# A residual convolution and Fourier layer on eight cores: all transposes of a chunk together, and one cast on GpSimd

## The edit

The diff changes three things. TensorE does all 32 transposes of a chunk, then both halves of the convolution of a chunk two later, then the pass along w of the chunk just transposed. For that the second pair of transposes gets PSUM banks of its own, and the result of the pass along w is copied out for every chunk instead of every fourth. The cast of partitions 96 to 127 into `q_upper` moves from VectorE to GpSimd, from the fifth chunk on. One VectorE cast (`q_lower`, every fourth chunk) gets another order of its elements.

```diff
+        def turn_bank(t, pair):
+            return (0 if t == T - 1 else 4) + 2 * pair
+        def w_out(t):
+            c0 = (256 + 128 * (t - (T - 2))) if t >= T - 2 else 512 + 384
+            return ps[1][:, 1024 + c0:1024 + c0 + 128]
...
# GpSimd
+                if t > FILL:
+                    pool.wait_ge(upper_rows_moved, t - FILL)
                 nc.gpsimd.tensor_scalar(scaled_buf[:, t % 2], xslot(t % XS), qtab[:, 0:1],
                                         qtab[:, 1:2], ALU.add, ALU.mult).then_inc(scaled, 1)
+                pool.wait_ge(scaled, t + 1)
+                pool.wait_ge(conv_half_done, 2 * t - 5)
+                rounded, g0 = scaled_buf[:, t % 2].rearrange("p (g w) -> p g w", g=4), 4 * (t % 4)
+                groups = 4 if g0 < 12 else 3
+                nc.gpsimd.tensor_copy(q_upper[96:128, g0 + 1:g0 + 1 + groups, 2:2 + HW],
+                                      rounded[96:128, 0:groups]).then_inc(upper_rows_moved, 1)
...
# ScalarE
+            for i in range(3, T + 3):
+                if i < T - 1 and i % 4 in (0, 3):
                     wrapped(i)
+                if i >= 4:
                     turned(i - 4, 0)
+                    turned(i - 4, 1)
                     if i - 4 < T - 2:
                         squared(i - 4)
+                        w_copied(i - 4)
...
# VectorE, quantise(t)
-                if g0 < 12:
-                    nc.vector.tensor_copy(q_upper[96:128, g0 + 1:g0 + 5, inner], rounded[96:128])
-                else:
-                    nc.vector.tensor_copy(q_upper[96:128, 13:16, inner], rounded[96:128, 0:3])
+                if t < FILL:
+                    groups = 4 if g0 < 12 else 3
+                    nc.vector.tensor_copy(q_upper[96:128, g0 + 1:g0 + 1 + groups, inner], rounded[96:128, 0:groups])
...
-                    last = nc.vector.tensor_copy(q_lower[0:32, 0:3, inner], rounded[0:32, 1:4])
+                    last = nc.vector.tensor_copy(
+                        q_lower[0:32, 0:3, inner].rearrange("p g (s w) -> p s g w", s=2),
+                        rounded[0:32, 1:4].rearrange("p g (s w) -> p s g w", s=2))
...
# TensorE
             def conv(t, h):
                 pe.wait_ge(quantised_done, t + 1 + h)
+                if t >= FILL and h == 0:
+                    pe.wait_ge(upper_rows_moved, t - FILL + 1)
...
+                if 0 < t < T - 1:
+                    pe.wait_ge(x1_transposed_copied, 2 * t - 1 + pair)
+                    if pair:
+                        pe.wait_ge(w_transform_copied, t)
...
+            for i in range(2, T + 2):
+                if i >= 4:
                     turn_x1(i - 4, 0)
                     turn_x1(i - 4, 1)
+                conv(i - 2, 0)
+                conv(i - 2, 1)
+                if i >= 4:
+                    along_w1(i - 4)
```

More of the change, by code:

```diff
@@ L117, in build, with halves_of @@
         square_scrap = area[:, 2 * q_size + 3 * FC:2 * q_size + 3 * FC + FC // 2].bitcast(BF16)
-        def halves_of(k):
+        def turn_bank(t, pair):
+            return (0 if t == T - 1 else 4) + 2 * pair
+        def halves_of(t, pair):
+            k = turn_bank(t, pair)
             c0 = 512 * (k % 4)
             return ps[k // 4][:, c0:c0 + 1024].rearrange("p (k s m) -> p k s m", k=2, m=64)
+        def w_out(t):
+            c0 = (256 + 128 * (t - (T - 2))) if t >= T - 2 else 512 + 384
+            return ps[1][:, 1024 + c0:1024 + c0 + 128]
         def turned_halves(t, pair):
@@ L214, in build @@
         scaled = sem("scaled")
+        wrapped_rows = sem("wrapped_rows")
         own_rows_done = sem("own_rows_done")
-        wrapped_rows = sem("wrapped_rows")
+        upper_rows_moved = sem("upper_rows_moved")
         quantised_done = sem("quantised_done")
@@ L446, in turned @@
                     act.wait_ge(w_transform_done, t - 1)
-                act.activation(turned_halves(t, pair), halves_of(4), ACT.Copy).then_inc(x1_transposed_copied, 1)
+                act.activation(turned_halves(t, pair), halves_of(t, pair), ACT.Copy).then_inc(x1_transposed_copied, 1)
             def squared(t):
@@ L457, in w_copied @@
                 act.wait_ge(w_transform_done, t + 1)
-                act.activation(rows_buf[:, (t - 3) * 128:(t + 1) * 128], bank(6), ACT.Copy).then_inc(
-                    w_transform_copied, 1)
+                act.activation(rows_buf[:, t * 128:(t + 1) * 128], w_out(t), ACT.Copy).then_inc(w_transform_copied, 1)
             def rows_copied(n):
@@ L491, in _ @@
                                scale=qtab[:, 1:2]).then_inc(scaled, 1)
-            for i in range(T + 20):
-                j = i - (T + 5)
-                if 3 <= i < T - 1 and i % 4 in (0, 3):
+            for i in range(3, T + 3):
+                if i < T - 1 and i % 4 in (0, 3):
                     wrapped(i)
-                if 6 <= i and i - 6 < T - 1 and (i - 6) % 4 == 3:
-                    w_copied(i - 6)
-                if 4 <= i and i - 4 < T:
+                if i >= 4:
                     turned(i - 4, 0)
+                    turned(i - 4, 1)
                     if i - 4 < T - 2:
                         squared(i - 4)
[L503 to L514, removed]
+                        w_copied(i - 4)
+            turned(T - 1, 1)
+            squared(T - 2)
+            for n in range(0, 8, 2):
+                rows_copied(n)
+            squared(T - 1)
+            root()
+            spectrum()
             def mixed_copy(n):
@@ L742, in rows_copied, with last_turned @@
                                           w_transform_turned_copied_vector, 1)
[L745 to L748, removed]
+            def last_turned():
+                dve.wait_ge(x1_transposed, 2 * T - 1)
+                dve.wait_ge(w_transform_done, T - 2)
+                nc.vector.tensor_copy(turned_halves(T - 1, 0), halves_of(T - 1, 0)).then_inc(last_x1_turned_vector, 1)
             def last_w_copied():
                 dve.wait_ge(w_transform_done, T)
-                nc.vector.tensor_copy(rows_buf[:, (T - 4) * 128:T * 128], bank(6)).then_inc(
+                nc.vector.tensor_copy(rows_buf[:, (T - 2) * 128:T * 128], ps[1][:, 1024 + 256:1024 + 512]).then_inc(
                     last_w_transform_copied_vector, 1)
@@ L759, in h_copied @@
                 nc.vector.tensor_copy(modes_buf, bank(7)).then_inc(h_transform_copied, 1)
[L762 to L772, removed]
+            for i in range(T + 3):
+                if i >= 3:
                     combine(i - 3, 0)
@@ L778, in _ @@
                     nc.vector.memset(q_lower[0:32, 15, 2:2 + HW], 0.0).then_inc(quantised_done, 1)
[L779 to L784, removed]
+            last_turned()
+            last_w_copied()
+            for n in range(1, 8, 2):
+                rows_copied(n)
+            h_copied()
+            sums()
+            variance()
+            spectrum()
             def mixed_copy(n):
@@ L900, in conv, with turn_x1 @@
                 last.then_inc(conv_half_done, 1)
-            def turn_x1(t, v):
-                if v == 0:
+            def turn_x1(t, pair):
+                if pair == 0:
                     pe.wait_ge(x1_half_done, 2 * t + 2)
[L906 to L921, removed]
@@ L924, in along_w1 @@
-            def along_w1(t):
[L925 to L929, removed]
+                if 0 < t < T - 1:
+                    pe.wait_ge(x1_transposed_copied, 2 * t - 1 + pair)
+                    if pair:
+                        pe.wait_ge(w_transform_copied, t)
@@ new lines, in turn_x1 @@
+                for v in (2 * pair, 2 * pair + 1):
+                    for g in range(4):
+                        for k in range(2):
+                            c0 = 256 * (v % 2) + 64 * g
+                            last = nc.tensor.transpose(bank(turn_bank(t, pair) + k)[:, c0:c0 + 64],
+                                                       xslot(t % XS)[64 * k:64 * k + 64,
+                                                                     g * HW + 128 * v:g * HW + 128 * v + 128],
+                                                       id_s[64 * k:64 * k + 64, 64 * k:64 * k + 64])
@@ L930, in along_w1 @@
+                last.then_inc(x1_transposed, 1)
+            def along_w1(t):
+                pe.wait_ge(x1_transposed_copied, min(2 * t + 2, 2 * T - 1))
+                if t == T - 1:
+                    pe.wait_ge(last_x1_turned_vector, 1)
                 for v in range(4):
                     for g in range(4):
-                        last = mm(ps[1][32 * g:32 * g + 32, 1024 + 128 * (t % 4):1024 + 128 * (t % 4) + 128],
-                                  ew_s[:, 32 * v:32 * v + 32], x1_turned[:, t % 2, v, 128 * g:128 * g + 128],
-                                  start=(v == 0), stop=(v == 3))
+                        last = mm(w_out(t)[32 * g:32 * g + 32], ew_s[:, 32 * v:32 * v + 32],
+                                  x1_turned[:, t % 2, v, 128 * g:128 * g + 128], start=(v == 0), stop=(v == 3))
@@ L939, in turn_rows @@
                 if n == 0:
```

(22 more changed lines are left out.)

## What the kernel has to compute

```python
def reference(x, weight, bias, R_real, R_imag):       # x: (8, 32, 512, 512) f32
    x = x + conv3x3_int8(_gn(x), weight, bias)        # _gn: 16 groups of 2 channels
    x = x + spectral(_gn(x), R_real, R_imag)
    return x

# conv3x3_int8: s = max(abs(t)) over the whole batch, q = clip(round(t * 127 / s), -127, 127),
#   for input and weights; convolution with padding 1; out * (sx * sw / 127**2) + bias
# spectral: rfft2 (ortho), 32 x 16 of its modes kept, 32 x 32 complex mix per mode
#   einsum('ijab,ejab->eiab'), all other modes zero, irfft2
```

## Baseline

| what | value |
|---|---|
| time, median of 3 runs | 1169.39 us (1166.53 to 1170.38) |
| the profiled execution's own time, its span on the slowest core | 1169.47 us, 1167.7 us |
| busy 880 to 960 us: TensorE, VectorE, ScalarE, GpSimd | 80.0, 79.6, 68.5, 30.9 of 80 us |
| granted TensorE clock there | 1.00 |
| VectorE casts L685, L686, L688, L693, mean | 708, 676, 759, 683 ns |
| casts of three rows instead of four, L690 and L695, mean | 949, 944 ns |
| ScalarE per chunk: two copies L447, square L452 | 1018 ns each, 1995 ns |
| DMA in the windows of 20 us from 860 to 960 us | 95 to 99% busy, 309 to 326 GB/s |

### One profiled run, no edit

How to read it: one execution, slowest core, us unless ns; L and a number is a source line. 1 busy time by engine, 2 the same in 40 slices (tenths; PEclk the granted TensorE clock), 3 DMA queues, 4 the chain that set the end, 5 groups by cost and what they waited for, 6 DMA issues and landing times.

```text
span 1167.7 us, 14280 instructions; the slowest of 8 cores (1155.5 to 1167.7 us)
## 1 busy us (share of the span) xinstructions
PE 741.0 (63%) x6058; PEld 277.0 (24%) x6058; DVE 832.5 (71%) x487; ACT 752.8 (64%) x834; POOL 70.4 (6%) x52
## 2 busy tenths in 40 slices
PE   3565666666565556665666566664899999777500
PEld 0111111111111111111111111111456666631100
DVE  1666687677776777777767777778999998469800
ACT  3767777777777777777777777777688887300000
POOL 3000000000000000000000000000333331000000
PEclk8657666656666665556666656666799999987755
DMA  9999999999999999999999999999989991799999
GB/s 285 342 341 341 342 338 345 340 341 342 338 340 338 341 338 341 346 343 336 342 343 343 345 342 342 343 330 343 317 277 320 330 305 42 262 296 318 361 356 335
DMA packets 35486, 379.69 MB, mean 325 GB/s; under 512 B 4256, under 2 KB 4576, under 8 KB 6496
## 3 DMA queue, kind: packets, MB, share of 16 engines
q1 hardware_dynamic: 30240, 345.09, 87.3%
q10 hardware_dynamic: 4608, 33.56, 8.1%
q0 software_dynamic: 576, 0.15, 0.1%
HBM read 326.35 MB, written 52.43 MB: 324 GB/s over the span
## 4 chain that ended last, share of the span: by engine, by line
DMA 55%; DVE 18%; PE 13%; ACT 8%; issue 1%; SPq 0%; DVEq 0%
DMA ring<-in_x 47%; ACT ring L412 5%; DVE x L560 5%; DVE ring L702 4%; PE ps L843 4%; DMA area<-in_x 4%; DMA out<-ring 3%; PE ps L896 3%; DVE ring L818 2%; PE ps L916 1%; DMA ring<-x_scratch 1%; DVE area L685 1%; ACT ps L398 1%; DVE area L686 1%; DVE area L688 1%
## 5 line engine op out<-in xcount | busy, mean ns | idle before, releaser
L560 DVE TENSOR_REDUCE x<-ring 128x1 f32<-128x4096 f32 x98 | 432.9, 4420 | 181.3 <-ACT ring L412 181.3
L843 PE MATMUL ps<-ring,spare 128*32 128x512 f32 x1600 | 332.3, 969 | 158.8 <-DMA ring<-in_x 158.8
L412 ACT ACTIVATE ring<-ring,x 128x4096 f32<-128x4096 f32 x98 | 363.5, 3709 | 3.2
L398 ACT ACTIVATE ps<-ps 128x512 f32<-128x512 f32 x128 | 74.4, 581 | 132.2 <-PE ps L843 132.0
L560 DVE TENSOR_REDUCE x<-area 128x1 f32<-128x4096 f32 x27 | 119.2, 4420 | 46.1 <-ACT area L412 46.0
L865 PE MATMUL ps<-spare 128*128 128x1 f32 x256 | 62.9, 315 | 112.4 <-ACT ps L398 112.4
L843 PEld LDWEIGHTS ps<-ring,spare 128*32 128x32 f32 x1600 | 65.2, 145 | 272.9 <-issue 246.3
L865 PEld LDWEIGHTS ps<-spare 128*128 128x128 f32 x256 | 51.9, 253 | 320.2 <-ACT ps L398 320.2
L843 PE MATMUL ps<-area,spare 128*32 128x512 f32 x448 | 93.5, 978 | 44.1 <-DMA area<-in_x 43.9
L896 PE MATMUL ps<-area,spare 128*64 128x512 bf16 x768 | 98.7, 394 | 10.3 <-DVE area L695 6.0
L412 ACT ACTIVATE area<-area,x 128x4096 f32<-128x4096 f32 x27 | 100.1, 3709 | 0.9
(11 more groups left out here) (161 smaller groups left out, 421.5 us busy)
## 6 DMA issues: line engine op xcount, KB each, us to landing
ring<-in_x SPq DMA_DIRECT2D x98, 2048.0 KB, 42.0
area<-in_x SPq DMA_DIRECT2D x27, 2048.0 KB, 42.1
ring<-in_xo SPq DMA_DIRECT2D x32, 1024.0 KB, 10.5
out<-ring ACTq DMA_DIRECT2D x23, 1024.0 KB, 31.8
x_scratch<-ring SPq DMA_DIRECT2D x18, 1024.0 KB, 13.1
ring<-x_scratch SPq DMA_DIRECT2D x9, 1024.0 KB, 18.0
area<-x_scratch SPq DMA_DIRECT2D x8, 1024.0 KB, 7.8
out<-area ACTq DMA_DIRECT2D x8, 1024.0 KB, 40.8
```

The source lines that it names most:

```text
L398: act.activation(bank(n % 3), bank(n % 3), ACT.Identity, accum_out=partial_sums[:, n:n + 1]).then_inc(group_partial_sums_done, 1)
L412: act.activation(gslot(n % NGS), gslot(n % NGS), ACT.Square, bias=st(1, n), accum_out=last_squares[:, 4 * (n - LT):4 * (n - LT) + 1] if n ...
L560: nc.vector.tensor_reduce(most, gslot(n % NGS), AXX, ALU.max).then_inc(largest_square_done, 1)
L843: last = mm(bank(n % 3)[32 * g:32 * g + 32, :], negm_s, gslot(n % NGS)[:, j * HW:(j + 1) * HW], start=(j < 4), stop=(j >= 4))
```

## Forecast, written ahead of the run

GpSimd's 4.1 us and VectorE's three casts of 2.0 us, excluding each other, were to set a period of 6.1 to 6.4 us over 28 chunks; less 3 us of load waits, about 28 us slower: 1197 us, range 1174 to 1212 us.

## Timing with the edit

The edit cost 1.8% of the run time.

The kernel takes 1190.27 us (median of 5 runs, 1186.13 to 1193.08) against 1169.37 us before: 1.018 of the time, 95% interval 1.0164 to 1.0197, slower by 20.9 us. The profiled execution, the fastest of the five, took 1186.13 us with a span of 1184.3 us on its slowest core, core 1.

The account below looks back on a forecast made before the run.

Parts of the forecast that it names:

- GpSimd and VectorE's bf16 casts shut each other out: Chunk stage: GpSimd's 2.05 us operation took 3.75 us beside VectorE's casts, and the cast under it 2.29 instead of 0.69 us.
- one collision in the trace before: Kernel before: a GpSimd operation of 2.05 us took 3.75 us, and the VectorE cast under it 2.29 instead of 0.69 us.
- GpSimd's cast was estimated at 2.05 us: GpSimd's new cast, 2,048 elements per partition like its scaling, was put at 2.05 us, making GpSimd's work 4.1 us per chunk.
- The floor of the period: Per chunk: VectorE's three casts, 2.0 us, must stand outside GpSimd's 4.1 us, so at least 6.1 us, about 6.4 us likely.
- 3 us of waits for late loads: Chunk stage: the slower pace was to take back some 3 us of waits for late loads.
- everything behind the stage moved by the whole amount: Work after the chunk stage: all of it was to shift by the stage's whole loss, about 28 us.
- The new order costs nothing: TensorE's new order with its copies per chunk was to cost nothing at the slower pace, as TensorE has slack.
- 0.2 us per chunk for grouping TensorE's work: TensorE: less switching between transposes and convolution was to save perhaps 0.2 us of its 5.13 us period.

## Review

### Why the prediction was right, and which term was mis-sized

**The main cause is that GpSimd and VectorE's bf16 casts shut each other out.** The prediction said so from one collision in the trace before, and the runs show it. The whole change has a ratio of 1.018 to the kernel before (1190.27 and 1169.37 us). In a second measurement, where the kernel before took 1163.85 us, the kernel took 1192.46 us with the cast alone moved (ratio 1.0251), 1159.86 us with the cast back on VectorE and all else changed, and 1158.58 us with a GpSimd cast of 16 columns instead of 512 and all waits kept. After the change VectorE's cast of 96 partitions has a mean of 1904 ns on the slowest core, 676 ns before, and 680 ns when GpSimd's cast is short. The Trainium skill (SBUF — State Buffer, Who interferes with whom) states that VectorE in a two-port mode and GpSimd share one pair of ports, that whoever begins first holds it for the whole instruction, and that a VectorE instruction with a single SBUF input outside these modes is not touched. The traces agree in the main: the casts go from 0.67 to 2.37 us behind a GpSimd cast of 2.06 us, and the combine (VectorE's addition of the convolution to the chunk), which reads one operand from PSUM, takes 2.46 us for its two halves in either kernel. In two points they differ: GpSimd's cast is held up behind two VectorE casts (3.36 us) on a core where its recorded start lies 0.33 us before theirs, and a GpSimd operation of 2.05 us keeps the casts off for 1.84 us of it.

**GpSimd's cast was estimated at 2.05 us; it takes 2.06 us on the slowest core.** The estimate came from GpSimd's scaling with as many elements per partition. That the cast is over 32 partitions and the scaling over 128 makes no difference that shows.

**The floor of the period was too high.** The prediction added 4.1 us of GpSimd and 2.0 us of VectorE's casts to at least 6.1 us per chunk, and took 6.4 us as likely. Five of the eight cores ran at 5.71 to 5.75 us. Both terms were too large, because both were taken from durations. A VectorE cast lasts 0.67 to 0.7 us, but the next one begins 0.60 us after it. And a GpSimd operation of 2.05 us keeps the casts off for about 1.84 us only, as core 2 shows in the first part of the stage (timeline of the kernel after):

```profile
878.27 3.31 POOL L389 TENSOR_SCALAR area<-ring,qtab 128x2048 int16<-128x2048 f32 x1 [0.20 <-POOL area L395]
878.54 0.67 DVE L696 CAST area<-area 96x2048 bf16<-96x2048 int16 x1
879.14 0.68 DVE L702 CAST area<-area 32x2048 bf16<-32x2048 int16 x1
...
881.64 1.89 POOL L395 CAST area<-area 32x2048 bf16<-32x2048 int16 x1
...
882.80 1.28 DVE L695 CAST area<-area 128x2048 bf16<-128x2048 int16 x1
...
883.73 3.31 POOL L389 TENSOR_SCALAR area<-ring,qtab 128x2048 int16<-128x2048 f32 x1 [0.20 <-POOL area L395]
```

GpSimd's scaling is held until VectorE's casts are through (879.14 + 0.60 = 879.74) and ends 1.84 us later, at 881.58. Counted like this, an estimate for the floor is 2 x 1.84 + 3 x 0.60 = 5.5 us, and the scaling recurs after 883.73 - 878.27 = 5.46 us. No core kept that pace. On core 0, where all casts are whole, 5.89 us lie between two combines: 2.38 us for the combine, 0.60 and 0.60 for two casts and 2.30 for the third, which waits for GpSimd; after the scaling 0.39 us pass in which no VectorE cast runs. Cores 1 and 3, which set the time, ran at 6.13 us: GpSimd's scaling begins only when VectorE's last cast has ended, goes on beside the combine and into the first cast (0.97 us instead of 0.67), and GpSimd's cast then holds up the second one (2.37 us).

**The sum came out 7 us high, and the term that was mis-sized is the period.** Forecast were 1197 us, measured 1190.27 us, inside the range of 1174 to 1212 us. The forecast added 28 us: a period between 6.1 and 6.4 us over 28 chunks, less 3 us of waits for late loads, all of it passed on to the work behind the stage. On core 1 of both profiled runs the first 28 intervals between combines take 171.05 us after and 145.43 us before (6.11 and 5.19 us each), so the kernel after loses 25.6 us there; the 145.43 us are 2.2 us more than on the cores without late loads (143.3 us). The last three intervals and the last combine give back 1.6 us. Nor was everything behind the stage moved by the whole amount: from the last combine to the first sum of the output the core takes 41.6 us instead of 45.3 us, and 0.9 us less behind that. It began the stage 2.4 us later. Together 25.6 - 1.6 - 3.7 - 0.9 + 2.4 = 21.8 us, the difference of its spans (1184.3 and 1162.5 us). Of these, the 3.7 and the 2.4 us are in part spread between cores: in the mean over all cores the gap behind the last combine falls from 45.1 to 43.1 us, and before the change the cores began the stage anywhere from 819.0 to 826.9 us.

**"The new order costs nothing" was right, and the rest of the diff gains a little.** With only the cast put back on VectorE the kernel takes 1159.86 us against 1163.85 us. The prediction's 0.2 us per chunk for grouping TensorE's work, for which it gave no row, was exact: TensorE needs 4.93 us instead of 5.13 us. But VectorE was as full as TensorE, with 5.12 us of work per chunk, and it comes down to 5.02 us only because the diff also writes the three-row cast of every fourth chunk in halves (0.55 us instead of 0.94), which the prediction did not count. By these numbers neither part alone would have shortened the period; no run takes them apart. The diff also reorders the work behind the stage, in lines that are left out of it above: the mean over the cores from first to last combine falls from 161.5 to 159.8 us, and that from the last combine to the first output sum from 45.1 to 43.7 us. In the whole change all this softens the loss: with the cast alone moved all cores ran at 6.35 us, with the rest beside it at 5.71 to 6.13 us. The halved cast is 0.10 us of that (one interval in four went from 6.43 to 6.04 us).

**Taking a cast from VectorE was worth little even without the exclusion.** With a GpSimd cast of 16 columns the kernel is 1.3 us faster than with the cast on VectorE (1158.58 and 1159.86 us, intervals of the ratios overlapping). VectorE then waits for TensorE, which needs 4.93 us per chunk, and loads arrive late: on core 0 GpSimd waits for them four times near the end of the stage, 3.54 us at most.

Not settled: what puts a core into the 5.75 us or the 6.13 us rhythm. Core 2 changed from the faster pace to the slower one after 884 us: TensorE paused for 1.27 us, the combine came 1.42 us late, and GpSimd's cast then waited 0.92 us for the convolution. No run was made to show that this is the cause.

### What to carry to other kernels

Before an operation is moved from VectorE to GpSimd, look in the trace at what each of them does when they meet: a duration that grows by the other's length means that only the sum of both counts, and an idle GpSimd is then no spare engine. Add up what each keeps the other waiting, from one start to the next, and not the durations: these gave 6.1 us here, where 5.46 us was reached. Moving 0.7 us of VectorE's work put some 1.84 us of GpSimd's in the way of casts of 0.6 us. What may stand beside GpSimd is work like the combine here, with an operand in PSUM; fill that first and count what is left over (2.4 us per chunk, of which the scaling already took 2.05 us).

Keep the parts of a change apart: this one hid a gain of 0.3%, from the rest of the diff, behind a loss of 2.5%, and that gain itself has three parts that no run separates.

### What the runs showed of the hardware that was not expected

- The same program settles into different rhythms on different cores of one run, 5.71 to 5.75 us and 6.13 us per chunk, and keeps them to the end of the stage; the way there takes three or four chunks on cores 1 and 3 and up to about twelve on the others, and core 2 ran eleven intervals of 4.22 to 6.04 us before it fell into the slower one. In the slower one, GpSimd's scaling takes 2.58 us beside the combine, against 2.05 us in the kernel before; no run here shows why.
- A VectorE cast of three rows of 512 (int16 to bf16, 32 partitions) took 944 ns, longer than one of four rows (683 ns). Written as two halves of each of the three rows, it took 550 ns. The slow form is not held up by GpSimd and does not hold it up: in the whole change, on all eight cores, one undivided three-row cast (L699) runs wholly beside a GpSimd cast and takes 948 to 949 ns, while the four-row cast behind it is held. Core 3, timeline:

```profile
824.90 0.68 DVE L696 CAST area<-area 96x2048 bf16<-96x2048 int16 x1
824.96 2.37 POOL L395 CAST area<-area 32x2048 bf16<-32x2048 int16 x1 [0.63 <-PE ps L902]
...
825.59 0.95 DVE L699 CAST area<-area 32x1536 bf16<-32x1536 int16 x1
...
826.55 1.33 DVE L702 CAST area<-area 32x2048 bf16<-32x2048 int16 x1
```

  With the cast alone moved, 16 more such pairs gave 934 to 950 ns. GpSimd's cast takes 2.37 us here because L696 is ahead of it: it ends 1.83 us after L696 has given way (824.90 + 0.60), as if L699 were not there. The fast forms are held: the divided three-row cast up to 2245 ns, the four-row casts up to 2379 ns. So beside GpSimd the slow form of a cast can be the better one; no kernel was made that uses it.
